# Causal attention as one straight program, the next image's preparation in one-bank units beside it

**Trace summary.** One profiled execution on the slowest core, in us unless ns is written; L12 is line 12 of the kernel. 1 busy time (PEld: TensorE's weight loads), 2 busy tenths in 40 slices (PEclk: granted clock), 3 DMA queues, 4 the chain that ended last, 5 costly groups with the idle time before them and its releaser, 6 DMA issues. The chain is left out here.

```text
span 15627.6 us, 281386 instructions
## 1 busy us (share of the span) xinstructions
PE 13134.9 (84%) x106722; PEld 4548.7 (29%) x106722; DVE 6033.3 (39%) x14367; ACT 11607.5 (74%) x14568; POOL 1010.0 (6%) x1112
## 2 busy tenths in 40 slices
PE   5689999989989998998999899887767678677788
PEld 3432232323323232332323233211123333332222
DVE  5554443434334343443434434210022322326666
ACT  0088889898898989889888888999966567552222
POOL 1110000000000000000000000000000000000000
PEclk7699999999999999999999999999978788788888
DMA  0000000000000000000000000000000000000000
GB/s 16 13 8 9 11 9 8 6 10 10 7 12 8 8 6 12 8 7 12 8 8 5 12 7 7 10 5 1 1 11 16 12 10 10 16 17 13 12 12 6
DMA packets 518771, 148.72 MB, mean 10 GB/s; under 512 B 513427, under 2 KB 517054, under 8 KB 517462
## 3 DMA queue, kind: packets, MB, share of 16 engines
q1 hardware_dynamic: 439654, 111.24, 3.3%
q10 hardware_dynamic: 77808, 19.54, 0.6%
HBM read 71.92 MB, written 59.04 MB: 8 GB/s over the span
## 5 line engine op out<-in xcount | busy, mean ns | idle before, releaser
L1487 ACT ACTIVATE probs<-ring 128x898 f32<-128x898 f32 (+1 forms) x11200 | 9326.9, 944 | 1045.7 <-PE ring L1438 1021.0
L1422 PE MATMUL acc<-probs,v 128*5 128x449 f32 x44800 | 5357.3, 547 | 752.5 <-ACT probs L1487 676.7
L1438 PE MATMUL ring<-qt,kt 32*128 32x449 bf16 (+1 forms) x22400 | 2259.6, 362 | 155.5 <-ACT probs L1487 147.2
L1438 PEld LDWEIGHTS ring<-qt,kt 32*128 32x128 bf16 (+1 forms) x22400 | 636.0, 91 | 4553.2 <-ACT probs L1487 3738.4
L308 ACT ACTIVATE ca_probs<-ca_ring 128x1024 f32<-128x1024 f32 (+3 forms) x1744 | 1307.0, 805 | 119.7 <-PE ca_ring L275 39.2
L1422 PEld LDWEIGHTS acc<-probs,v 128*5 128x5 f32 x44800 | 709.8, 85 | 2173.5 <-issue 2107.4
L2188 ACT ACTIVATE moe_gate<-moe_ps_a 128x512 f32<-128x512 f32 (+1 forms) x616 | 339.6, 551 | 928.0 <-PE moe_ps_w L2149 928.0
L272 PE MATMUL ca_ring<-ca_qkt 128*128 128x512 bf16 (+3 forms) x3488 | 756.6, 329 | 29.7 <-ACT ca_probs L308 19.8
L242 PE MATMUL ca_acc<-ca_probs,ca_v 128*17 128x512 f32 (+3 forms) x6976 | 732.2, 491 | 9.3 <-ACT ca_probs L308 4.7
L822 POOL TENSOR_TENSOR arena<-arena,hm 128x392 f32<-128x392 f32 x512 | 438.2, 886 | 4358.0 <-DVE arena L917 4316.0
L2148 PE MATMUL moe_ps_a<-moe_f,moe_w_whole 64*128 64x512 f32 (+1 forms) x1232 | 664.6, 621 | 29.0 <-DVE moe_hid L2079 23.2
(11 more groups left out here) (344 smaller groups left out, 12762.1 us busy)
## 6 DMA issues: line engine op xcount, KB each, us to landing
w_x<-tokens SPq DMA_DIRECT2D x512, 12.2 KB
tokens<-arena SPq DMA_DIRECT2D x512, 12.2 KB
w_x<-padded SPq DMA_DIRECT2D x512, 12.2 KB
padded<-arena SPq DMA_DIRECT2D x512, 12.2 KB
x<-seq SPq DMA_DIRECT2D x8, 800.0 KB, 5.2
ca_x<-seq SPq DMA_DIRECT2D x8, 800.0 KB, 5.6
ca_x_res<-seq SPq DMA_DIRECT2D x8, 800.0 KB, 7.2
x<-ca_y ACTq DMA_DIRECT2D x40, 160.0 KB, 2.2
```

The costliest lines, as they stand in the source:

```text
L1422: ins = mm.matmul(acc[32 * h:32 * h + D + 1, 0:WIDTHS[qb]], v[b % 2][0:keys_of(t), t, 4 * hg + h, :], probs[0:keys_of(t), h % 2, 0:WIDTHS[ ...
L1438: ins = mm.matmul(ring[0:keys_of(t), n % RING, h % 2, 0:WIDTHS[qb]], kt[s % 2][rows, t * P:t * P + keys_of(t)], qt[s % 2][rows, qb * WIDE: ...
L1487: sc.activation(pb[n % PROBS][0:keys_of(t), :, 0:width], ring[0:keys_of(t), n % RING, :, 0:width], ACT.Exp).then_inc(exp_done, 1)
```

**Old kernel.**

| what | value |
|---|---|
| median of 3 runs | 15618.97 us (15604.46 to 15619.82) |
| the profiled execution | 15629.59 us |
| its span in the profile | 15627.6 us |
| TensorE busy | 13134.9 us (84%) |
| ScalarE busy | 11607.5 us (74%) |
| VectorE busy | 6033.3 us (39%) |
| causal stage, from its first `ca_xs` instruction to the end of its last exponential | 11498.5 to 13901 us |

**Task.**

```python
h = _rmsnorm(x, ln1_w)
q = (h @ wq.T).reshape(Bx, Tx, NH, HD).transpose(0, 2, 1, 3)
k = (h @ wk.T).reshape(Bx, Tx, NKV, HD).transpose(0, 2, 1, 3)
v = (h @ wv.T).reshape(Bx, Tx, NKV, HD).transpose(0, 2, 1, 3)
...
q = q * cos + _rotate_half(q) * sin
k = k * cos + _rotate_half(k) * sin
...
scores = jnp.einsum('bhtd,bhsd->bhts', q, k) / jnp.sqrt(jnp.float32(HD))
scores = jnp.where(causal[None, None], scores, jnp.float32(-1e+30))
att = jax.nn.softmax(scores, axis=-1)
y = jnp.einsum('bhts,bhsd->bhtd', att, v).transpose(0, 2, 1, 3).reshape(Bx, Tx, Cx)
x = x + y @ wo.T
```

**Modification.** The loop over images is written out as one list of events, which every engine walks through in the same order. The preparation of image p + 1 and the output part of image p - 1 become slots, mostly one PSUM bank each, spread evenly between the 102 steps of image p that are not the first of their block. The preparation of image 0 stands ahead of all, in the six banks of `ring`; all later units share one bank, `side`, with the turning of the sums. Units have 4 tiles instead of 5. `qkt`, `v`, `o`, `z` and the slots are doubled. A turn unit is now one head of 4 tiles (512 columns) instead of 6 heads of one tile (768). All evictions of units go to VectorE, also those that ScalarE did; ScalarE keeps the exponentials and one square root an image. The slots of key parts that GpSimd copied, the first bf16 part and the squares that ScalarE made are VectorE's too. The last block of queries is 65 wide instead of 128. The stores are issued from the sync engine's queue. The branch for large scores stays, with its own banks.

```diff
-def causal_attention(nc, src, x2, base, w_qkv, w_out, norm_col, cos, sin, later_in, later_t_in,
-                     ident_in):
+CH, CKV, CD = 4, 2, 16
+CN = CH + CKV
+WD = P
+SPANS = [[(P * max(t - 4 * q, 0), t >= 4 * q) for t in range(4 * q + 4)] for q in range(QBLOCKS)]
+SPANS.append([(0, t == TILES - 1) for t in range(TILES)])
+C_WIDTHS = [QW] * QBLOCKS + [LAST]
+C_STEPS = sum(map(len, SPANS))
+C_BEFORE = [sum(map(len, SPANS[:q])) for q in range(BLOCKS + 1)]
+C_BANKED = ("xt", "qkv", "turn", "sums", "ot", "proj")
+
+
+def c_embed_slots(b):
+
+    slots = [[("load_x", b)], [], [], [("centre", b, 0)], [("square", b, 0)], [("scale", b, 0)], [], [("rms", b, 0)], [("centre", b, 1)]]
+    for j in range(UPS):
+        more = j + 1 < UPS
+        slots.append([("xt", b, j)] + [("square", b, j + 1)] * more)
+        slots.append([("qkv", b, j)] + [("scale", b, j + 1)] * more)
+        slots.append([("rotary", b, j)])
+        slots.append([("norms", b, j)] + [("rms", b, j + 1)] * more + [("centre", b, j + 2)] * (j + 2 < UPS))
+    return slots + [[("k_part", b)], [], [], [], [("product", b)], [("root", b)], [], [("bound", b)], [], [], [], [("flag", b)]]
+
+
+def c_turn_slots(b):
+
+    slots = [[("build", b, 0, 0)], [("build", b, 0, 1)]]
+    for j in range(UPS):
+        more = j + 1 < UPS
+        for h in range(CN):
+            slots.append([("turn", b, j, h)] + [("build", b, j + 1, (h - 2) // 2)] * (more and h in (2, 4)))
+    return slots
+
+
+def c_finish_slots(b):
+
+    slots = [[("load_res", b)]]
+    for j in range(UPS):
+        slots += [[("ot", b, j)], [("proj", b, j)]]
+    return slots
+
+
+def causal_timeline():
+
+
+
+    events = []
+    for slot in c_embed_slots(0) + c_turn_slots(0):
+        events += slot
+    fill = sum(e[0] in C_BANKED for e in events)
+    for p in range(B):
+        beside = (c_finish_slots(p - 1) if p else []) + (c_embed_slots(p + 1) + c_turn_slots(p + 1) if p + 1 < B else [])
+        at, of, taken = 0, sum(len(s) - 1 for s in SPANS), 0
+        for q in range(BLOCKS):
+            for t in range(len(SPANS[q])):
+                events.append(("scores", p, q, t))
+                if t == 1 and (p or q):
+                    events.append(("sums", p * BLOCKS + q - 1))
+                if t >= 1:
+                    at += 1
+                    while taken < at * len(beside) // of:
+                        events += beside[taken]
+                        taken += 1
+                events.append(("weigh", p, q, t))
+        assert taken == len(beside)
+    events += [("weigh", B, 0, 0), ("sums", B * BLOCKS - 1)]
+    for slot in c_finish_slots(B - 1):
+        events += slot
+    return events, fill
+
+
...
+        def bank(n):
+
+            return ring[:, n % FILL_BANKS // 2, n % 2, :] if n < fill else side[:, :]
+
+        def room(n):
+
+            return max(n - FILL_BANKS + 1, 0) if n < fill else n
...
-                with pe.Fori(0, B) as b:
-                    for g in range(GROUPS):
...
-                    turn(turn_ready, lambda t: (turned_out_dve, START + ODD * b + t // 2) if t % 2
-                         else (turned_out_act, START + EVEN * b + t // 2))
...
-                        core.tensor(pe, nb, units, work, last, ident[:, :])
-                    core.tensor_end(pe, nb, units, work, ident[:, :])
...
+                def qkv(b, j):
+                    u, tiles = number["qkv", b, j], up_tiles(j)
+                    nt, at = len(tiles), slice(tiles.start, tiles.stop)
+                    if j == 0 and b >= 2:
+                        dve.wait_ge(weighed, START + C_STEPS * (b - 1))
+                    got = bank(u)[:, 0:nt * P].rearrange("p (t h d) -> p t h d", h=2 * C // CD, d=CD)
+                    dve.wait_ge(side_ready, START + u + 1)
+                    vec.tensor_scalar(qk[:, at, 0:CH, :], got[:, :, 0:CH, :], float(CD) ** -0.5, None, ALU.mult)
+                    vec.tensor_copy(qk[:, at, CH:CN, :], got[:, :, CH:CN, :])
+                    vec.tensor_copy(v[b % 2][:, at, :, 0:CD], got[:, :, CN:CN + CKV, :]).then_inc(side_out, 1)
...
+                def build(b, j, part):
+                    tiles = up_tiles(j)
+                    if part == 0:
+                        lay_out(j, 0, steps.link)
+                    else:
+                        lay_out(j, 1, steps.link)
+                        vec.tensor_copy(slots[j % 2][:, 0:len(tiles), 0:CH, 6 * CD:6 * CD + 3], shift[:, tiles.start:tiles.stop, :, :]).then_inc(slots_ready, 1)
+                        dve.wait_ge(slots_ready, START + UPS * b + j + 1)
+
+                def turn(b, j, h):
+                    u, nt = number["turn", b, j, h], len(up_tiles(j))
+                    dve.wait_ge(side_ready, START + u + 1)
+                    vec.tensor_copy(qkt[b % 2][:, h, QW * j:QW * j + nt * P], bank(u)[:, 0:nt * P]).then_inc(side_out, 1)
+
+                def ot_(b, j):
+                    u, nt = number["ot", b, j], len(up_tiles(j))
+                    dve.wait_ge(side_ready, START + u + 1)
+                    vec.tensor_copy(ot[:, 0:nt * P], bank(u)[0:C, 0:nt * P]).then_inc(side_out, 1)
...
+                def weigh(p, q, t):
+
+                    nb = p * BLOCKS + q - 1
+                    if t == 0 and nb >= 0:
+                        width = C_WIDTHS[nb % BLOCKS]
+                        dve.wait_ge(weighed, START + step_of(p, q, t))
+                        vec.tensor_copy(acc_sb[:, 0:width], acc[:, 0:width]).then_inc(acc_copied, 1)
...
+                def turn(b, j, h):
+                    u = number["turn", b, j, h]
+                    if h == 0:
+                        pe.wait_ge(slots_ready, START + UPS * b + j + 1)
+                    pe.wait_ge(side_out, START + room(u))
+                    pe.sem_inc(taken, 1)
+                    turned(bank(u), j, h).then_inc(side_ready, 1)
...
+                def proj(b, j):
+                    u = number["proj", b, j]
+                    pe.wait_ge(side_out, START + max(room(u), out_of("ot", b, j)))
+                    pe.sem_inc(taken, 1)
+                    for i in range(len(up_tiles(j))):
+                        ins = mm.matmul(bank(u)[:, i * C:(i + 1) * C], ot[:, i * P:(i + 1) * P], wo[:, :], start=True, stop=True)
+                    ins.then_inc(side_ready, 1)
+
+                def scores(p, q, t):
+
+                    first, diagonal_ = SPANS[q][t]
+                    keys, width = keys_of(t), C_WIDTHS[q]
+                    if q == 0 and t == 0:
+                        pe.wait_ge(side_out, START + out_of("turn", p, UPS - 1, CN - 1))
+                        pe.sem_inc(taken, 1)
+                    for half_ in range(2):
+                        n = 2 * step_of(p, q, t) + half_
+                        if n >= RING:
+                            pe.wait_ge(exp_done, START + n - RING + 1)
+                        for h in (2 * half_, 2 * half_ + 1):
+                            ins = mm.matmul(ring[0:keys, n % RING, h % 2, first:width], qkt[p % 2][:, CH + h // 2, t * P:t * P + keys],
+                                            qkt[p % 2][:, h, QW * q + first:QW * q + width], start=True, stop=True)
+                            if diagonal_:
+                                corner = min(P, width - first)
+                                ins = mm.matmul(ring[0:keys, n % RING, h % 2, first:first + corner], ident_b[:, 0:keys], later_b[:, 0:corner],
+                                                start=False, stop=True, skip_group_check=True)
+                        ins.then_inc(scores_ready, 1)
+
...
+                def sums(nb):
+
+                    u, width = number["sums", nb], C_WIDTHS[nb % BLOCKS]
+                    pe.wait_ge(acc_copied, START + nb + 1)
+                    pe.wait_ge(side_out, START + room(u))
+                    pe.sem_inc(taken, 1)
+                    for i in range(-(-width // P)):
+                        cols = slice(i * P, min(i * P + P, width))
+                        ins = mm.transpose(side[0:cols.stop - cols.start, i * P:(i + 1) * P], acc_sb[:, cols], ident[:, :])
+                    ins.then_inc(side_ready, 1)
+
```

More of the change, by code:

```diff
@@ L1509, in causal_attention @@
+def causal_attention(nc, src, x2, base, w_qkv, w_out, norm_col, cos, sin, later_in, later_t_in, ident_in):
+    tag = "ca"
+    timeline, fill = causal_timeline()
+    number = {}
+    for e in timeline:
+        if e[0] in C_BANKED:
+            number[e] = len(number)
     with ExitStack() as ctx:
@@ L1511, in causal_attention @@
         sb = lambda name, shape, dt=F32: sb_(f"{tag}_{name}", shape, dt)
+        both = lambda name, shape, dt=F32: [sb(f"{name}{u}", shape, dt) for u in range(2)]
         ps = lambda name, shape: ps_(f"{tag}_{name}", shape)
@@ new lines, in causal_attention @@
+        half = sb("half", [P, UP])
+        x = sb("x", [P, TILES, C])
+        x_res = x
+        z = both("z", [P, TILES, C])
+        xs = both("xs", [P, UP, C])
+        sq = sb("sq", [P, UP, C])
```

(105 more changed lines are left out.)

712 lines of the change are left out of this document (254 added, 458 removed).

**Effect.** Run time went down by 2.8%.

The kernel takes 15178.4 us (median of 4 runs, 15175.17 to 15180.49) where the kernel before took 15617.53 in the same comparison: a ratio of 0.9723, 95% interval 0.9708 to 0.9739, 439 us less. The forecast was 14,920 with 14,800 to 15,060, so the time fell as forecast, but by 439 us where the sum gave 699.

The account below looks back on a forecast made before the run. The prediction took the kernel as bounded by its order: preparation, attention and output in a row, 302 us an image. 120 + 7 x 200 + 180 + 17 = 1717 us for 2416, 699 less, gave 14,920 us, range 14,800 to 15,060.

Parts of the forecast that it names:

- the sum: Causal stage: 120 + 7 x 200 + 180 + 17 = 1717 us where 8 x 302 = 2416 stood, 699 us less.
- the parts before stood in a row with engines half idle: Each of 8 images: preparation 109 us, attention 176 and output 17 one after another; no engine full in the preparation.
- The 882 us: Preparation and output of seven images, 7 x 126 us, leave the path by standing beside attention.
- Attention with the output part beside it, 180 us: The last image, with no preparation beside it, was expected to take 180 us.
- The first preparation, 120 us forecast: Preparation ahead of the first image's attention, with VectorE alone: 120 us in the forecast's total.
- The last output part, 17 us forecast as before: Output after the last image's attention: 17 us in the forecast's total, the output time of the kernel before.
- 200 us for an image with a preparation beside it: Seven images with a preparation beside their attention: 200 us each, where an image took 302 in all.
- TensorE's side work of 28 us, less some slack: Beside attention: 37 + 13 us of TensorE's busy time at a low clock, estimated at 28 at full clock, less slack.
- 176 less 3: Attention of 176 us, of which the last block, 65 wide, gives perhaps 3 us back.
- The narrow block, 10 to 15 us: Last block: a step takes only 0.7 us, each slot some 1.3, which exposes 10 to 15 us.
- Waits at other slots, a few us: Slots outside the last block: TensorE waiting for VectorE adds a few us.
- the strongest way to the other side: TensorE waits at each of 108 slots, 1.3 us or more; image over 305 us, kernel about 15,650; slower had 0.03.

**Why the forecast had the direction right and the size wrong.**

**The main cause of the outcome.** The kernel became 439 us faster because the preparation of seven images and the output of seven no longer stand alone on the path: an image took 302 us (109 preparation, 176 attention, 17 output) and now takes 238. With the preparation put back behind the attention, everything else as changed, an image took 340 us and the kernel 15,894.6, 716 us more than changed and 275 more than before (157 of the 340 are the preparation, in its new units). Putting the output beside the attention was not tried alone. The gain is less than the 126 us an image that left the path, because the preparation beside the attention costs 55 us an image: 237.8 against 182.6 in the last image, which has none. Nearly half of that, 24.5 us, arises in the last block of queries, 65 wide, where a chain of TensorE, VectorE and the single side bank (1.47 us for a turn) is longer than a step.

**That the parts before stood in a row with engines half idle: right.** The 882 us did leave the path.

**Attention with the output part beside it, 180 us: right,** 182.6. Two terms at the ends were too small. The first preparation, 120 us forecast, took 128 from its first instruction on VectorE (11,489.8 us) to the first exponential (11,617.6). The last output part, 17 us forecast as before, took 33 after the last image (13,444.1 to 13,476.9): it now goes through the one side bank, in units of four tiles. The cause of its length was not tested.

**200 us for an image with a preparation beside it: wrong, and this is nearly the whole miss.** Six images at 237.8 and the first, without an output part, at 217 give 244 us over the forecast; the missing gain is 258, and the last output part adds 16 and the first preparation 8. (The causal stage took 1,987 us, 270 over the sum of 1,717. The stage before took 2,420 for the 2,416 of the sum, and the other stages make up the rest of the difference.) Before, an image's attention of 176 us had TensorE busy for 173.4 and standing for 2.6. In an image of the changed kernel, 237.4 us, TensorE is busy for 212.8 and stands for 24.6. So of the 61 us that the image grew, 39 are busy time of TensorE, part of it at half the clock, and 22 are its waits. In the terms of the sum:

- *TensorE's side work of 28 us, less some slack.* The step that failed first, in two ways. 176 less 3, plus 28, 10 to 15 and a few would have been about 216; the forecast said 200, which takes 16 us of slack that no row showed. A wide step before was 1.95 us and its two parts 0.97 and 0.98, so almost nothing was free. And the 28 us were too few: TensorE works 45.8 us on the side bank in an image with a preparation and 15.1 in the last, so the preparation alone is 30.7 us, and with its output part and the low clock TensorE's busy time rose by 39 us where 28 less 3 was forecast.
- *The narrow block, 10 to 15 us.* The mechanism was right, the size was half: it cost 24.5 us, 42.4 where it takes 17.9 alone. A step with a turn took 1.47 us against the 1.3 forecast, and one with a build (VectorE's making of what the next turns read) about 2.05. The forecast counted the eviction, and neither the VectorE work that stands ahead of it in the same queue nor TensorE's turns at half the clock (0.58 us for 0.39). With copies of 128 columns in place of 512 (0.29 us, not 0.69) the block took 32.7 us, 9.7 less: the chain through the copy set its pace, shown by a change of VectorE's work alone. The other 14.8 us stayed, and there TensorE's own work at the low clock (1.11 us a step) was the limit at the plain steps.
- *Waits at other slots, a few us.* In the six wide blocks an image with a preparation took 30 us more than the last one. In image 2 they took 32 us more, and TensorE was busy for 21 of these and stood for 11. Two pauses that fall in the block of 24 steps, which cost 10.4 us more, were missed, and the code shows both: the branch for large scores, now in the middle of an image, and the square root, now between exponentials. Without the branch that block took 5.7 us less, an image 3.3 less and the kernel 15,154.7; without the root 2.7, 2.5 and 15,166.2. The 12 us without the root are within the noise of the comparison. Before, both stood in the preparation, where such pauses were part of its 109 us. In the block of 8 steps (6.1 us more) all units are of the output part, which stand there instead of being spread over the image.

The six wide blocks of image 2 and of image 7:

```profile
12072.30:12268.90 196.60, 182.48 (x1318) 68.24 (x1337) 91.44 (x269) 149.03 (x172) 14.19 (x16) 0.96 0.09 18
13261.60:13426.20 164.60, 161.85 (x1164) 51.70 (x1183) 15.98 (x48) 145.99 (x169) 0.00 (x0) 0.99 0.04 9
```

**What the strongest way to the other side said,** that TensorE waits at each slot for VectorE, was the right mechanism at partial strength: in a wide step with one turn the turn costs 0.22 us, in the narrow block about 0.75, and as the second of two units in one gap 1.25. That last number comes from a kernel with no unit in the narrow block: the block fell to 17.4 us, yet the kernel rose to 15,264.4. There 17 steps of an image held two units of the side bank, and a step with two turns took 3.43 us for 2.18. Putting the second unit of a pair behind the weighing, with the same work, took 65 us of that back (15,199.0). So the same amount of side work costs more or less by its distance from the unit ahead; its amount counts too, as the 39 us above show.

**What stays open.** The wide block with the normalization (40.6 against 31.6 us) was read from the trace only: TensorE waits there for normalized tokens that come through VectorE and GpSimd. One such wait, of 2.0 us, stands in this block of image 2; a step with a projection took 3.04 us from weighing to weighing (12132.90 to 12135.94) where a plain one takes 1.95, with TensorE at work nearly all the time. The shares were not isolated. What part of the narrow block's cost the low clock has was not separated either. Nor was a second side bank tried: six banks are the ring, one is `acc` and one `side`.

**What to carry to other kernels.**

Work that is set beside a saturated loop costs first its own time on the engine that is full, here 31 us of TensorE for a preparation, and where it goes through one shared bank also what its chain (make, evict, free the bank) exceeds the space to the next unit. So price it by step. Two units in one gap cost more than one in each of two. The shortest steps hide such a chain least, but emptying them did not pay here: with their units moved to the wide steps the kernel took 86 us more, and with the pairs set apart as well it was no faster than with the units left in the short steps. Take as slack in a tight loop only what a row shows; where two parts of 0.97 and 0.98 us fill a step of 1.95, there is none. Look also for the pauses, such as branches and table loads, that were cheap in a phase with idle engines and now land in the middle of the busy one, and for the part that is left alone at the end in the new, smaller units: the last output part took 33 us for 17.

**What the runs showed of the hardware.**

- A read of a flag with its branch held TensorE for 3.33 us with nothing to wait for, and in the 4.5 us behind the pause the granted clock was 0.63 where it was 1.00 before and 0.99 after: the second weighing there took 1.91 us where one takes 1.05.
- The narrow block with side units ran at a granted clock of 0.57, after 5.4 us at 1.00 in which TensorE was busy for only 2.65, and in the last image, without a preparation's units, at 1.00. It stood 11 of 43 us in the one and 2 of 18 in the other. With shorter copies it stood 5 of 33 us, and the clock was 0.64. A turn of four tiles took 0.58 us at the lower level and 0.39 at the full one; with short copies a step with one turn and no wait took 1.11 us and 0.86.
- Table load, square root and table load followed one another on ScalarE within 0.02 us, and took it off its exponentials for 2.90 us in all.
